# A mixture-of-experts layer: 18 batches in the first group, rows sent behind every fourth result, 24 result buffers

## The diff under test

The first group takes the rows of 18 batches instead of 20, so it has 79 tiles and the second has 63. While the first group's results go out, a batch of the second group is sent before every fourth result (was: sixth). The ring of result buffers has 24 places instead of 16, and VectorE's unrolled loop of tile steps is as long as the ring. The buffers into which results are read back (`yb`) move to the space of the raw weights. The transposes of the last chunks of x and of the weights start two attention steps earlier, as the table of the first group is made two steps earlier.

```diff
-    NB0 = 20
+    NB0 = 18
     NTILE0 = 2 * NB0 * TPB + E - 1
     NTILE = 2 * NT + 2 * (E - 1)
...
-        FOLD_STEP, X_STEP = 2, 4
+        FOLD_STEP, X_STEP = 2, 2
         W_STEP = X_STEP + NCH - EARLY_X
...
-        XR, YR = 4, 16
+        XR, YR = 4, 24
...
-        yb = late([P, U, TPB, 2, P])
+        yb = carver(w_rows)([P, U, TPB, 2, P])
...
-            BETWEEN = 6
+            BETWEEN = 4
             for j in range(NTILE0):
                 if j % BETWEEN == 0 and NB0 + j // BETWEEN < NB:
                     scatter(NB0 + j // BETWEEN)
```

## The computation

```python
# x: 32 batches of 256 tokens of 128 channels, float32
# attention with batch-normalised q, k, v and two projections, then a residual and a layer norm
x = _layernorm(x + attention(x), axis=-1)
# feed-forward: 8 experts, the top 2 of them per token
logits = _ln(xf, router_ln_scale, router_ln_bias) @ router_w.T + router_b
topw, topi = jax.lax.top_k(softmax(logits), 2)          # weights normalised to sum 1 -> gates
def expert(ls, lb, W1, B1, W2, B2):                     # 128 -> 512 -> 128
    h = gelu(_ln(xf, ls, lb) @ W1.T + B1)
    return h @ W2.T + B2
out = einsum('te,etd->td', gates, experts)
x = _layernorm(x + out, axis=-1)
```

## Where the time went without the edit

| what | before |
|---|---|
| time, median of 3 runs | 654.03 us (651.11 to 659.18) |
| profiled execution, its own time | 655.15 us |
| span of its trace | 653.2 us |
| TensorE (PE) busy | 488.8 us (75%) |
| GpSimd (POOL) busy | 305.3 us (47%) |
| ScalarE (ACT) busy | 363.6 us (56%) |
| VectorE (DVE) busy | 301.0 us (46%) |
| mean granted TensorE clock | 0.864 |
| chain that ended last: PE | 49% |
| chain that ended last: another core or an unknown queue | 16% |
| 142 result DMAs issued on POOL | 137.5 us |
| 128 row DMAs issued on POOL | 125.8 us |

### One profiled run, no edit

One profiled execution on the slowest core, in us unless ns is written; L12 is line 12 of the kernel. 1 busy time (PEld: TensorE's weight loads), 2 busy tenths in 40 slices (PEclk: granted clock), 3 DMA queues, 4 the chain that ended last, 5 costly groups with the idle time before them and its releaser, 6 DMA issues.

```text
span 653.2 us, 15570 instructions
## 1 busy us (share of the span) xinstructions
PE 488.8 (75%) x3652; PEld 453.9 (69%) x3653; DVE 301.0 (46%) x1608; ACT 363.6 (56%) x933; POOL 305.3 (47%) x361
## 2 busy tenths in 40 slices
PE   7879585666667866787778777787799999999500
PEld 6768475555556656687777767787699999999400
DVE  0376664556456784222222221222243477884383
ACT  0057454435445674455544444555477789898584
POOL 4000644565465201544565555544544466666573
PEclk9689886779678978978877899977899999999855
DMA  9940111111111101222222212211222456653272
GB/s 227 362 119 1 39 34 34 34 47 34 34 42 48 47 22 30 58 56 62 76 66 57 61 53 61 62 54 53 57 67 65 131 140 170 168 139 105 77 205 79
DMA packets 66035, 53.52 MB, mean 82 GB/s; under 512 B 11986, under 2 KB 59218, under 8 KB 65970
## 3 DMA queue, kind: packets, MB, share of 16 engines
q1 hardware_dynamic: 53136, 33.27, 19.3%
q0 software_dynamic: 8640, 17.97, 8.4%
q10 hardware_dynamic: 4194, 1.53, 1.0%
HBM read 28.43 MB, written 24.31 MB: 81 GB/s over the span
## 4 chain that ended last, share of the span: by engine, by line
PE 49%; another core or an unknown queue 16%; DVE 13%; issue 7%; ACT 5%; DMA 3%; SPq 2%; ACTq 1%; POOL 0%; POOLq 0%; DVEq 0%
PE bank L796 19%; PE bank L806 18%; PE bank L789 3%; DMA xT<-ybuf 2%; DMA x_all<-L_attn_x 1%; SPq L378 1%; DVE x_all L1146 1%; PE bank L700 1%; ACT xT L826 1%; ACT xT L937 1%; ACTq L921 1%; DVE ix L1179 1%; DVE st L1172 1%; PE bank L756 1%
## 5 line engine op out<-in xcount | busy, mean ns | idle before, releaser
L547 POOL DMA_INDIRECT ybuf<-xT,yrow x142 | 137.5, 969 | 188.9 <-DVE yrow L1275 145.5
L796 PE MATMUL bank<-xT 128*128 128x128 f32 x1136 | 166.9, 294 | 26.0 <-ACT xT L826 24.2
L806 PE MATMUL bank<-w2T,xT 128*128 x1136 | 164.9, 292 | 18.0 <-ACT xT L937 9.4
L536 POOL DMA_INDIRECT queue<-x_all,pos_i x128 | 125.8, 983 | 106.8 <-DVE pos_i L1187 70.3
L796 PEld LDWEIGHTS bank<-xT 128*128 128x128 f32 x1136 | 149.9, 206 | 29.5 <-ACT xT L826 26.1
L806 PEld LDWEIGHTS bank<-w2T,xT 128*128 128x128 f32 x1136 | 151.1, 207 | 21.2 <-issue 21.0
L1265 DVE TENSOR_TENSOR xT<-bank,b_bc 128x128 f32<-128x128 f32 x142 | 41.4, 291 | 216.7 <-PE bank L806 136.5
L826 ACT ACTIVATE xT<-w1T,zero_col 128x512 f32 x142 | 102.2, 721 | 35.0 <-issue 26.9
L937 ACT ACTIVATE xT<-bank 128x512 f32<-128x512 f32 x142 | 82.7, 583 | 26.3 <-PE bank L796 14.3
L826 ACT ACTIVATE xT<-bank,one_col 128x128 f32<-128x128 f32 x142 | 51.6, 364 | 80.7 <-remote 37.8
L789 PE MATMUL bank<-ident,xT 128*128 128x128 f32 x142 | 42.2, 297 | 11.8 <-DVE xT L1272 7.9
(11 more groups left out here) (223 smaller groups left out, 765.2 us busy)
## 6 DMA issues: line engine op xcount, KB each, us to landing
xT<-queue SPq DMA_DIRECT2D x142, 66.0 KB
xT<-ybuf SPq DMA_DIRECT2D x32, 256.0 KB
x_all<-L_attn_x SPq DMA_DIRECT2D x16, 256.0 KB, 7.3
w_rows<-L_ffn_w SPq DMA_DIRECT2D x16, 256.0 KB, 5.5
out<-x_all SPq DMA_DIRECT2D x32, 128.0 KB
ybuf<-xT,yrow POOLq DMA_INDIRECT x142
queue<-x_all,pos_i POOLq DMA_INDIRECT x128
queue<-pad_rows SPq DMA_DIRECT2D x2, 528.0 KB, 10.9
```

Source lines behind the costliest of these rows:

```text
L536: pool.indirect_dma_start(out=queues[b >= NB0], out_offset=bass.IndirectOffsetOnAxis(pos_i[:, b, t, c:c + 1], 0), in_=x_all[:, b * TPB + t ...
L547: pool.indirect_dma_start(out=ybuf, out_offset=bass.IndirectOffsetOnAxis(yrow[:, q:q + 1], 0), in_=ysb[:, q, :], in_offset=None).then_inc( ...
L796: last = mm(bank[2 + s][:, h * P:(h + 1) * P], w1c[:, (q - 1) % XR, h * P:(h + 1) * P], xgT[:, s, :], start=True, stop=True)
L806: last = mm(bank[4 + s][:, 0:P], hs[:, s, h, :], w2T[:, bass.ds(e, 1), h, :].rearrange("p a d -> p (a d)"), start=(h == 0), stop=(h == HC ...
```

## Timing with the edit

Slower: a run takes 7.5% more time than it did.

The changed kernel takes 702.43 us (median of 10 runs, 697.64 to 707.16) against 653.15 us for the kernel before (median of 10, 649.31 to 659.18). The ratio is 1.0747, with a 95% interval of 1.0697 to 1.0797: it is 7.5% slower, some 49 us. The profiled execution took 702.95 us and its span is 701.2 us, 48.0 us more than before.

What follows compares the result with a forecast made beforehand. It took the first group as bound by TensorE between sendings and by something else at each sending. Moved sendings, net +5.8 us, and late batches, +3.8 us, summed to +9.6 us: 663 us predicted, range 650 to 675.

Steps and rivals of the forecast that it cites:

- The late batches 18 and 19 queue up at 1.91 us each, +3.8 us: At the end, batches formerly read back before the last result landed now queue behind the second group: +3.8 us.
- Two sendings (each is GpSimd's four DMAs with the rows of one batch) move from the attention to the first group: Attention ends 6.2 us sooner at 3.1 us a sending; first group's tiles pay 12 us at 6 us each: net +5.8 us.
- A sending costs the chain about 6 us, and sending more often gains nothing: First group: 18.0 us between sendings, six tiles needing 12 us, leaves about 6 us; every fourth result only brings sendings closer.
- A result lands about two microseconds after its issue, so 16 buffers were enough and 24 gain nothing: Ring of result buffers: with landing about two microseconds after issue, going from 16 to 24 buffers gains nothing.
- The forecast's strongest counter-case: Standstill at a sending waits for a result buffer; 24 buffers save 4 us at 13 sendings, about 612 us; faster-by-over-2% chance 0.07.
- The earlier transposes cost nothing: Transposes of the last chunks of x and weights, two attention steps earlier: taken as zero.

## Review

### Why the prediction was wrong

The main cause of the measured slowdown is the order of SyncE's DMAs at the end of the kernel. With 18 batches in the first group, no batch is read back early any more, and each later read-back is issued behind the store of the batch only two earlier, which is normalised only after the previous read-back has been worked on. The read-backs run one at a time, 5.30 us a batch instead of 1.91. Between 14 batches lie 13 spacings, so that is 13 x 3.39 = 44.1 us; the two additional late batches at the old pace are 2 x 1.91 = 3.8 us. Together they are 47.9 us, and the stretch behind the last matmul grew by 47.8 us, of the 49 us that the kernel lost. With its lead given back, that is, with nothing but three read-backs ahead of the first store, the changed kernel took 658.65 us; with nothing but two stores moved, which takes the lead away, the kernel before took 702.01 us.

The prediction was 663 us, at most 675. Step by step:

- *The late batches 18 and 19 queue up at 1.91 us each, +3.8 us.* This is the step that failed. That two more batches would be late was right; that they and the twelve others would keep the pace of before was taken from a row whose cause had not been read. The pace of 1.91 us existed because the two early read-backs had put SyncE two ahead of its stores. The change takes away those two, and the term measured +47.8 us (88.5 against 40.7 us behind the last matmul). With the lead given back this stretch is 43.0 us, so two more late batches alone cost 2.3 us, near the 3.8 of the prediction.
- *Two sendings (each is GpSimd's four DMAs with the rows of one batch) move from the attention to the first group: -6.2 us there, +12 us here, net +5.8 us.* The direction of both was right and the first was mis-sized. Six kernels were profiled once each, three with 20 batches in the first group and three with 18. The second tile's transpose, on TensorE, starts at 243.4 to 246.1 us with 20 and at 228.7 to 235.0 us with 18, on the mean 12.3 us sooner; with the earlier transposes in it, that is about 6 us for each moved sending, and not 3.1. From there to the last matmul the kernels with 20 take 364.8 to 370.8 us and those with 18 take 376.3 to 381.4 us, on the mean 10.2 us more, near the 12, which stood for the additional sendings alone. The net of some 6 us isn't seen: the last matmul ends at 608.4 to 616.9 us with 20 and at 605.0 to 613.7 us with 18. The spread is wide, though: the changed kernel with and without its lead is the same up to the end of the tiles, and its two profiles differ by 7.6 us there. With the lead given back the changed kernel is slower than before by 5.05 us in the medians and by 1.45% (0.9 to 2.0%), 6 to 13 us, in the ratio of the runs. What that is, beyond the 2.3 us at the end, stays open.
- *A sending costs the chain about 6 us, and sending more often gains nothing.* Right in the main. The 6 us came from one pair of sendings, 18.0 us apart, and ten spacings in that trace are 17.6 to 20.1 us, 18.7 on the mean: 6.7 us a sending at 2.0 us a tile. With the ring, the place of `yb` and the spacing of the change in the kernel before, a sending came every 14.5 us with four tiles between, 6.5 us a sending, and the time was the same (ratio 0.9978).
- *A result lands about two microseconds after its issue, so 16 buffers were enough and 24 gain nothing.* The conclusion was right, by the same run, which had 24. No run gives the landing itself; in the kernel before the first read-back that waits for all results was issued 2.5 us after the last result's DMA had started (616.48 against 613.98 us). The forecast's strongest counter-case, a kernel of 612 us because the standstill waits for a buffer, fell with it.
- *The earlier transposes cost nothing.* No run had them alone. They are in the runs with 18 batches above, together with the group sizes.

The profile before held a hint. At the end of the kernel its read-backs and stores were both issued by SyncE in turn, and one read-back took 2.98 us or more from issue to landing in the chain, yet batches came every 1.91 us. That is only possible with more than one in the air, and the question to ask was what put the second one there. The shortest of these read-backs:

```profile
635.57 2.98 DMA xT<-ybuf
```

### What to carry to other kernels

A pace read from a trace belongs to the order of issues that made it. Before it is used as a price, ask how many transfers are in the air, what let them get there, and whether the change touches that. Where one queue issues loads and waits for stores in turn, the lead of the load over the store is a parameter as much as the number of buffers: here the four buffers let no second read-back out once the store stood two batches behind. Let it be a constant of its own, and don't leave it to the difference of two other constants, which a change of group sizes can bring to zero without a sign. Here it was `NB0 - FIN`, the batches of the first group less the 18 that are read back during the second group's tiles.

### What the runs showed of the hardware that was not expected

The standstill at a sending costs much the same however far apart the sendings lie (6.7 us each with six tiles between them and 6.5 us with four, means of ten spacings, at 2.0 us a tile), though GpSimd's four DMAs take only four times 0.96 us and the 0.3 us between. ScalarE and VectorE stand still in it, and the profile names no releaser. At the sending at 363 us in the kernel before, their first instructions behind it had idled for 7.21 and 3.83 us:

```profile
370.49 0.29 DVE L1265 TENSOR_TENSOR xT<-bank,b_bc 128x128 f32<-128x128 f32 x1 [7.21 <-remote]
370.50 0.37 ACT L826 ACTIVATE xT<-bank,one_col 128x128 f32<-128x128 f32 x1 [3.83 <-remote]
```

No run here isolates its mechanism. What is shown is that it isn't the ring of results: with 24 places instead of 16, in the kernel before with the old group sizes, it cost 6.5 us.

The TensorE clock of the stretch behind the last matmul is granted at 0.52 in the kernel after, near the lower of its two levels (1.2 GHz), with no matmul in it; it costs nothing there. In the stretch of the tiles it is 0.89 against 0.91 before.
